# Batched T·x with residual in split fp32r: a new order of the first steps, three turns moved from TensorE to VectorE, and the first loads re-sequenced

## The chip, the cores and the metric

The kernel runs on one core of a Trainium2 chip. Times are device microseconds (us) of one execution. TensorE (PE in the profile) multiplies; VectorE (DVE), ScalarE (ACT) and GpSimd (POOL) prepare operands; SyncE (SP) and ScalarE start the DMA transfers.

## The reference

```python
# x: (8, 512, 512) fp32, itok: (8,) in 1..98, T: (100, 512, 512) fp32
Tb = T[itok - 1]
return x + jnp.einsum('bij,bjk->bik', Tb, x)
```

## The kernel before

Work is cut into 32 **units** U = 4b + n: batch b (0 to 7), block n (0 to 3) of 128 rows of the chosen matrix T. Two neighbouring units are a **pair** p; the loop on every engine runs over k = 0 to 15, one pair of units each. x of a batch is held as four row tiles, handled in two **halves** h = 2b and 2b + 1.

The product is made exact enough for fp32 from three fp32r products for each unit, 4 matmuls of 128x512 each, always in the order written out in the code of `pe`:

- `multiply_high(U)` (L420): same = TH · xH. TH and xH are T and x with the low mantissa bits dropped, cut by ScalarE (`cut_T`, `cut_T_pair` L211/L218; `cut_first_x`, `cut_x_half` L190/L199).
- `multiply_low(U)` (L431): same += TL · xL. TL is made by VectorE (L339/L345), xL by GpSimd (L278) and for batch 0 by VectorE (L310).
- `seed(U)` (L226, ScalarE) copies same, scaled, to diff; `multiply_diff(U)` (L442) then adds TD · xD. TD is made by GpSimd (L283/L291), xD by VectorE (L321) from xL and `xH_copy` (ScalarE, L205).
- `sum_up(U)` (L353, VectorE) subtracts diff from x and writes out_sb; SP stores halves of a batch.

T must be transposed first (**turned**). A block is turned either by TensorE (`turn`, L403, four 128x128 products with a unit matrix) from plain rows, or by VectorE (`turn`, L328, one STREAM_TRANSPOSE), whose block must be loaded in four pieces of 32 partitions (L148, 64 KB each) instead of one transfer (L144). Before, TensorE turns units 0 to 6 and VectorE 7 to 31. `turned` is one PSUM tile of two places, so U can be turned only when TL of U - 2 is done.

Each engine works through its list in the order of the code and waits at semaphores; nothing is scheduled at run time. DMA queues: SP issues T of batch 0, x of batch 1, T of batches 1 and 2, then in a loop T of batch b + 3 and the two stores of batch b. ScalarE issues x of batch 0 (two tiles singly, then tiles 2 and 3 together), itok, and x of batches 2 to 7. x has 4 slots, T 3, out 2: the sum of batch b + 2 waits for the stores of batch b (`stored`).

A warm-up on TensorE (`warm_up`, `rewarm`) runs until T's first block has landed.

Of the kernel before, what the change touches and what calls it, by code (L numbers as in the profile page):

```python
# [5 lines left out]
def cond_resid(nc, x, itok, T, out):  # L6
# [14 lines left out]
    N = D // P  # L21
# [7 lines left out]
    BY_PE = [N, N - 1] + [0] * (B - 2)  # L29
    FIRST_X = [(0, 1), (1, 2), (2, 4)]  # L30
    WARM, REWARM = 7, 3
# [10 lines left out]
    with ctx:  # L42
# [49 lines left out]
        def single_units(k):  # L92
            return [2, 3] if k == 0 else []

        def T_pairs(k):
            return [p for p in {0: [], 1: [2, 3]}.get(k, [k + 2]) if p < PAIRS]

        def x_halves(k):
            return [h for h in [k + 2] if h < 2 * B]
# [56 lines left out]
        def _(sp):  # L156
# [8 lines left out]
            load_T(sp, t, 0)  # L165
# [21 lines left out]
        def _(act):  # L187
# [44 lines left out]
            for done, (u, end) in zip(first_x_loaded, FIRST_X):  # L232
                act.dma_start(x_sb[0][:, u:end], x_part[0, :, u:end]).then_inc(done, 16)
            act.dma_start(itok_sb[:], itok_row).then_inc(itok_loaded, 16)
            for u in range(N):
                cut_first_x(u)
            cut_T(0)
            copy_xH_half(0)
            cut_T(1)
            copy_xH_half(1)  # L240
            for k in range(PAIRS):
                b = k // 2
                seed(2 * k)
# [10 lines left out]
                seed(2 * k + 1)
                for U in single_units(k)[1:]:
                    cut_T(U)
                for h in x_halves(k):
# [11 lines left out]
        def _(pool):  # L269
# [26 lines left out]
            for k in range(PAIRS):  # L296
                for U in single_units(k)[:1]:
                    cut_T(U)
                for h in x_halves(k):
                    cut_x_half(h)  # L300
                for U in single_units(k)[1:]:
                    cut_T(U)
                for p in T_pairs(k):
                    cut_T_pair(p)

        @block.vector
        def _(dve):
# [76 lines left out]
        def _(pe):  # L384
# [20 lines left out]

            def turn_pair(p):
                for U in (2 * p, 2 * p + 1):
                    if by_pe(U):
                        turn(U)
# [50 lines left out]
            for k in range(PAIRS):  # L460
# [4 lines left out]
                for U in single_units(k)[:1]:  # L465
                    turn(U)
                for p in T_pairs(k)[:1]:
                    if k != 2:
                        turn_pair(p)
# [29 lines left out]
```

## Time and profile before

| | us |
|---|---|
| median of 3 runs (106.63 to 107.93) | 107.25 |
| the profiled execution | 107.07 |
| its span in the trace | 105.1 |

| engine | busy us | share of the span | instructions |
|---|---|---|---|
| PE | 97.5 | 93% | 452 |
| DVE | 84.4 | 80% | 96 |
| POOL | 73.2 | 70% | 38 |
| ACT | 67.3 | 64% | 86 |

The span is the trace's own length; the time of the execution is 2.0 us longer. TensorE's granted clock is the full one (2.4 GHz) in all slices but the last. A page's share is an average over the start (0 to 29 us, where the first operands are made), a regular middle, and a tail in which VectorE has nothing left to turn.

### The profile page before, as it was taken

What the parts mean: (1) busy time and instruction counts of PE and PEld (TensorE: products, weight loads), DVE (VectorE), ACT (ScalarE), POOL (GpSimd) and SP (SyncE); (2) the same over time, 40 slices, a digit from 0 to 9 for tenths busy, and PEclk for the clock granted to TensorE, in tenths of its full rate; (3) what the DMA queues carried; (4) which work ended last, traced back from release to release, by engine and by line L of the source; (5) the groups of instructions that cost most, each with busy time, mean ns of one, the idle gap of its engine ahead of it and who ended that gap; (6) DMA issues with size and microseconds to landing.
All of it is one profiled execution on the core that took longest, in us unless ns stands there. A gap on an engine that the chain in (4) does not pass through costs nothing.

```text
span 105.1 us, 1790 instructions
## 1 busy us (share of the span) xinstructions
PE 97.5 (93%) x452; PEld 81.3 (77%) x452; DVE 84.4 (80%) x96; ACT 67.3 (64%) x86; POOL 73.2 (70%) x38
## 2 busy tenths in 40 slices
PE   4958999999699999999999999999999999999960
PEld 4947888888488887888888888888888888888840
DVE  0164764897999999999999999999999999932250
ACT  0765696777458687777777777776767777711110
POOL 2000569996989797989898998989898979830000
PEclk9999999999999999999999999999999999999997
DMA  1999999995498979996899889994799850422064
GB/s 53 291 244 425 404 262 277 335 189 117 133 278 302 360 200 245 309 389 171 215 347 359 186 204 362 262 350 119 243 291 361 327 206 0 199 112 87 0 258 141
DMA packets 19164, 25.27 MB, mean 240 GB/s; under 512 B 2131, under 2 KB 15187, under 8 KB 18259
## 3 DMA queue, kind: packets, MB, share of 16 engines
q1 hardware_dynamic: 17568, 17.18, 54.9%
q10 hardware_dynamic: 1586, 8.00, 23.4%
q8 instruction: 3, 0.05, 0.2%
q14 instruction: 7, 0.05, 0.1%
HBM read 16.78 MB, written 8.39 MB: 239 GB/s over the span
## 4 chain that ended last, share of the span: by engine, by line
PE 82%; DMA 5%; DVE 4%; ACT 2%; issue 2%; SPq 2%; DVEq 0%
PE same L420 26%; PE same L431 26%; PE diff L442 25%; DMA T_sb<-T 5%; PE turned L403 3%; SPq L158 1%; DVE TL L345 1%; DVE turned L328 1%; DVE xD L321 1%; ACT TH_r L218 1%; ACT xH_copy L205 1%; PE same L394 1%; PE diff L452 1%; PE same L452 0%; SPq L144 0%
## 5 line engine op out<-in xcount | busy, mean ns | idle before, releaser
L291 POOL TENSOR_TENSOR TD_r<-TH_r,TL 128x1024 fp32r<-128x1024 f32 x14 | 33.8, 2416 | 6.5 <-issue 5.6
L278 POOL TENSOR_TENSOR xL<-x_sb,xH 128x1024 fp32r<-128x1024 f32 x14 | 33.8, 2413 | 1.4 <-ACT xH L199 1.0
L420 PE MATMUL same<-xH,TH_r 128*128 128x512 f32 x128 | 34.6, 392 | 0.0
L442 PE MATMUL diff<-xD,TD_r 128*128 128x512 f32 x124 | 33.7, 392 | 0.9 <-DVE xD L321 0.9
L431 PE MATMUL same<-xL,TL 128*128 128x512 f32 x128 | 34.4, 390 | 0.0
L226 ACT ACTIVATE diff<-same 128x512 f32<-128x512 f32 x31 | 18.0, 582 | 20.7 <-PE same L431 13.5
L431 PEld LDWEIGHTS same<-xL,TL 128*128 128x128 f32 x128 | 24.0, 188 | 5.0
L420 PEld LDWEIGHTS same<-xH,TH_r 128*128 128x128 f32 x128 | 23.8, 188 | 5.1 <-ACT TH_r L211 0.2
L442 PEld LDWEIGHTS diff<-xD,TD_r 128*128 128x128 f32 x124 | 23.0, 188 | 6.0 <-DVE xD L321 1.3
L328 DVE STREAM_TRANSPOSE turned<-T_sb 128x512 f32<-128x512 f32 x25 | 26.4, 1108 | 0.2
L353 DVE TENSOR_TENSOR out_sb<-x_sb,diff 128x512 f32<-128x512 f32 x31 | 21.3, 687 | 6.1 <-PE diff L442 6.1
L321 DVE SCALAR_TENSOR_TENSOR xD<-xL,xH_copy 128x1024 fp32r<-128x1024 f32 x16 | 19.5, 1218 | 2.4 <-POOL xL L278 1.5
L345 DVE SCALAR_TENSOR_TENSOR TL<-TH_r,turned 128x1024 fp32r<-128x1024 f32 x14 | 17.1, 1224 | 0.7 <-ACT TH_r L218 0.7
L218 ACT ACTIVATE TH_r<-turned 128x1024 fp32r<-128x1024 f32 x14 | 14.4, 1028 | 3.9 <-POOL TD_r L291 2.2
L205 ACT ACTIVATE xH_copy<-xH 128x1024 f32<-128x1024 f32 x16 | 16.4, 1025 | 0.0
L199 ACT ACTIVATE xH<-x_sb 128x1024 fp32r<-128x1024 f32 x14 | 14.8, 1054 | 0.0
L283 POOL TENSOR_TENSOR TD_r<-TH_r,TL 128x512 fp32r<-128x512 f32 x4 | 5.2, 1304 | 11.0 <-DVE TL L339 10.1
L310 DVE TENSOR_TENSOR xL<-x_sb,xH 128x512 fp32r<-128x512 f32 x4 | 2.7, 690 | 5.8 <-ACT xH L190 5.8
L403 PEld LDWEIGHTS turned<-eye,T_sb 128*128 128x128 f32 x28 | 4.2, 206 | 2.1 <-DMA T_sb<-T 1.7
L403 PE MATMUL turned<-eye,T_sb 128*128 128x128 f32 x28 | 4.4, 285 | 1.5 <-DMA T_sb<-T 1.5
L389 PE MATMUL diff<-eye 128*128 128x128 f32 x16 | 3.6, 421 | 1.5 <-POOL eye L272 1.5
L339 DVE SCALAR_TENSOR_TENSOR TL<-TH_r,turned 128x512 fp32r<-128x512 f32 x4 | 2.7, 686 | 2.4 <-ACT TH_r L211 2.3
(20 smaller groups left out, 19.4 us busy)
## 6 DMA issues: line engine op xcount, KB each, us to landing
out<-out_sb SPq DMA_DIRECT2D x14, 512.0 KB, 5.7
T_sb<-T SPq DMA_DIRECT2D x100, 64.0 KB, 4.0
x_sb<-x ACTq DMA_DIRECT2D x6, 1024.0 KB, 6.9
T_sb<-T SPq DMA_DIRECT2D x2, 512.0 KB, 6.8
x_sb<-x SPq DMA_DIRECT2D x1, 1024.0 KB, 8.6
T_sb<-T SPq DMA_DIRECT2D x3, 256.0 KB, 5.8
x_sb<-x ACTq DMA_DIRECT2D x2, 256.0 KB, 3.8
x_sb<-x ACTq DMA_DIRECT2D x1, 512.0 KB, 4.8
```

The costliest lines, as they stand in the source:

```text
L205: nc.scalar.activation(xH_copy[:], half(xH, h).bitcast(fp32), COPY).then_inc(xH_copied, 2)
L218: nc.scalar.activation(TH_r[p % T_SETS][:], turned[:], COPY, scale=LEAN / RADIX).then_inc(TH_ready, 2)
L226: nc.scalar.activation(diff[U % 2][:], same[U % 2][:], COPY, scale=-(RADIX + 1.0)).then_inc(seeded, 1)
L278: nc.gpsimd.tensor_tensor(half(xL, h), x_sb[b % X_SLOTS][:, i:i + 2], half(xH, h).bitcast(fp32), ALU.subtract).then_inc(xL_ready, 2)
L291: nc.gpsimd.tensor_tensor(TD_r[s][:], TH_r[s][:].bitcast(fp32), TL[s][:].bitcast(fp32), ALU.subtract).then_inc(TD_ready, 2)
L321: nc.vector.scalar_tensor_tensor(half(xD, h), half(xL, h).bitcast(fp32), -RADIX, xH_copy[:], ALU.mult, ALU.add).then_inc(xD_ready, 2)
L328: nc.vector.transpose(turned[:, U % 2].rearrange("p u (m q) -> p m u q", q=Q), T_sb[b % T_SLOTS][:, n].rearrange("p (m c u) -> p m u c", c ...
L345: nc.vector.scalar_tensor_tensor(TL[s][:], TH_r[s][:].bitcast(fp32), -RADIX, turned[:], ALU.mult, ALU.add).then_inc(TL_ready, 2)
L353: nc.vector.tensor_tensor(out_sb[b % OUT_SLOTS][:, n], x_sb[b % X_SLOTS][:, n], diff[U % 2][:], ALU.subtract).then_inc(sum_ready, 1)
L420: nc.tensor.matmul(same[U % 2][:], TH_r[p][:, i, j], xH[s][:, j], start=(j == 0), stop=False)
L431: done = nc.tensor.matmul(same[U % 2][:], TL[p][:, i, j], xL[s][:, j], start=False, stop=(j == N - 1))
L442: done = nc.tensor.matmul(diff[U % 2][:], TD_r[p][:, i, j], xD[s][:, j], start=False, stop=(j == N - 1), skip_group_check=True)
```

## The change

What moves:

- **Turns.** `BY_PE` now lists units {0, 1, 2, 6}: units 3, 4 and 5 go from TensorE to VectorE. Their blocks, and T's blocks 0 and 1 of batch 1, are loaded in pieces.
- **First loads.** x's tiles 2 and 3 of batch 0 move from ScalarE's queue to SP's, behind T's first block. SP then waits until that block has landed, and only then issues T's blocks 1 and 2 in one transfer (512 KB), block 3 in four pieces, x of batch 1, and T of batches 1 and 2.
- **ScalarE.** TH of unit 0 is cut ahead of xH of tiles 2 and 3. Units 2 and 3 are cut as a pair. Both halves of xH of batch 1 are cut in k = 0. `seed(3)` comes right behind `seed(2)`.
- **VectorE.** Pairs 1 and 2 are turned and cut in k = 0, ahead of `sum_up(0)`. In k = 2, xD of half 3 and `sum_up(3)` come ahead of the turns of units 8 and 9, and nothing stands between these turns and TL of pair 4.
- **TensorE.** turn(2) follows multiply_low(0), turn(6) follows multiply_diff(2); two warm-up products fewer.

```diff
-    BY_PE = [N, N - 1] + [0] * (B - 2)
+    BY_PE = [0, 1, 2, N + 2]
-    WARM, REWARM = 7, 3
+    WARM, REWARM = 5, 3
-        def single_units(k):
-            return [2, 3] if k == 0 else []
         def T_pairs(k):
-            return [p for p in {0: [], 1: [2, 3]}.get(k, [k + 2]) if p < PAIRS]
+            return [p for p in {0: [1, 2]}.get(k, [k + 2]) if p < PAIRS]
         def x_halves(k):
+            return [h for h in {0: [2, 3], 1: []}.get(k, [k + 2]) if h < 2 * B]
+        def copied_halves(k):
             return [h for h in [k + 2] if h < 2 * B]
             if b == 0:
-                return {0: (1, 1), 1: (2, 1), 2: (N, 1)}
+                return {0: (1, 1), 1: (3, 1), 3: (N, G)}
...
             t = matrix(itok_row[0:1, 0:1])
-            load_T(sp, t, 0)
+            load_T(sp, t, 0, slice(0, 1))
+            load_first_x(sp, 2)
+
+            wait_T_loaded(sp, 0)
+            load_T(sp, t, 0, slice(1, None))
             load_x(sp, 1)
...
-            for done, (u, end) in zip(first_x_loaded, FIRST_X):
-                act.dma_start(x_sb[0][:, u:end], x_part[0, :, u:end]).then_inc(done, 16)
+            for i in range(2):
+                load_first_x(act, i)
             act.dma_start(itok_sb[:], itok_row).then_inc(itok_loaded, 16)
-            for u in range(N):
-                cut_first_x(u)
+            cut_first_x(0)
+            cut_first_x(1)
             cut_T(0)
+            cut_first_x(2)
+            cut_first_x(3)
...
                 seed(2 * k)
-                for U in single_units(k)[:1]:
-                    cut_T(U)
-                for h in x_halves(k):
+                if k == 1:
+                    seed(3)
+                for h in x_halves(k)[:1]:
                     cut_x_half(h)
                 for p in T_pairs(k)[:1]:
                     cut_T_pair(p)
...
             cut_x_half(0)
             cut_T(1)
+            turn_pair(1)
             cut_x_half(1)
-            for k in range(PAIRS):
-                for p in T_pairs(k)[:1]:
+            cut_T_pair(1)
+            turn_pair(2)
+            sum_up(0)
+            sum_up(1)
+            cut_T_pair(2)
+            for k in range(1, PAIRS):
+                if k == 2:
+
+                    cut_x_half(3)
+                    sum_up(3)
+                for p in T_pairs(k):
                     turn_pair(p)
-                for h in xD_halves(k):
-                    cut_x_half(h)
-                if k:
+                if k != 2:
+                    for h in xD_halves(k):
+                        cut_x_half(h)
+                if k > 2:
                     sum_up(2 * k - 1)
```

How the lists of two engines and a queue read, first before, then now. In brackets stand the semaphores that an instruction waits for.

VectorE, from xD of half 0 to TL of pair 3, before:

```order
L321 SCALAR_TENSOR_TENSOR xD<-xL,xH_copy 128x1024 [waits xH_copied,first_xL_ready]
L339 SCALAR_TENSOR_TENSOR TL<-TH_r,turned 128x512 [waits TH_ready]
L321 SCALAR_TENSOR_TENSOR xD<-xL,xH_copy 128x1024 [waits xH_copied,first_xL_ready]
L339 SCALAR_TENSOR_TENSOR TL<-TH_r,turned 128x512 [waits TH_ready] x2
L353 TENSOR_TENSOR out_sb<-x_sb,diff 128x512 [waits diff_ready]
L321 SCALAR_TENSOR_TENSOR xD<-xL,xH_copy 128x1024 [waits xH_copied,xL_ready]
L353 TENSOR_TENSOR out_sb<-x_sb,diff 128x512 [waits diff_ready]
L345 SCALAR_TENSOR_TENSOR TL<-TH_r,turned 128x1024 [waits TH_ready]
L328 STREAM_TRANSPOSE turned<-T_sb 128x4x4x32 [waits TL_ready,T_loaded1_3]
L353 TENSOR_TENSOR out_sb<-x_sb,diff 128x512 [waits diff_ready]
L345 SCALAR_TENSOR_TENSOR TL<-TH_r,turned 128x1024 [waits TH_ready]
```

VectorE, from TL of unit 1 on, now:

```order
L348 SCALAR_TENSOR_TENSOR TL<-TH_r,turned 128x512 [waits TH_ready]
L337 STREAM_TRANSPOSE turned<-T_sb 128x4x4x32 [waits TL_ready,T_loaded0_3]
L330 SCALAR_TENSOR_TENSOR xD<-xL,xH_copy 128x1024 [waits xH_copied,first_xL_ready]
L354 SCALAR_TENSOR_TENSOR TL<-TH_r,turned 128x1024 [waits TH_ready]
L337 STREAM_TRANSPOSE turned<-T_sb 128x4x4x32 [waits TL_ready,T_loaded1_0]
L337 STREAM_TRANSPOSE turned<-T_sb 128x4x4x32 [waits TL_ready,T_loaded1_1]
L362 TENSOR_TENSOR out_sb<-x_sb,diff 128x512 [waits diff_ready] x2
L354 SCALAR_TENSOR_TENSOR TL<-TH_r,turned 128x1024 [waits TH_ready]
L337 STREAM_TRANSPOSE turned<-T_sb 128x4x4x32 [waits TL_ready,T_loaded1_3]
L330 SCALAR_TENSOR_TENSOR xD<-xL,xH_copy 128x1024 [waits xH_copied,xL_ready]
L354 SCALAR_TENSOR_TENSOR TL<-TH_r,turned 128x1024 [waits TH_ready]
```

Three more turns stand in this stretch, and the two single cuts of units 2 and 3 have become one of a pair.

ScalarE, from the first seed to the second half of xH of batch 1 and the pairs behind it, before:

```order
L226 ACTIVATE diff<-same 128x512 [waits same_ready]
L211 ACTIVATE TH_r<-turned 128x512 [waits TL_ready,turned_by_pe]
L199 ACTIVATE xH<-x_sb 128x1024 [waits x_loaded1]
L226 ACTIVATE diff<-same 128x512 [waits same_ready]
L211 ACTIVATE TH_r<-turned 128x512 [waits TL_ready,turned_by_pe]
L205 ACTIVATE xH_copy<-xH 128x1024 [waits xD_ready,xH_ready]
L138 DMA x_sb<-x 128x2048
L226 ACTIVATE diff<-same 128x512 [waits sum_ready,same_ready]
```

and now:

```order
L235 ACTIVATE diff<-same 128x512 [waits same_ready]
L208 ACTIVATE xH<-x_sb 128x1024 [waits x_loaded1]
L227 ACTIVATE TH_r<-turned 128x1024 [waits turned_by_dve,turned_by_pe]
L235 ACTIVATE diff<-same 128x512 [waits same_ready]
L208 ACTIVATE xH<-x_sb 128x1024 [waits x_loaded1]
L214 ACTIVATE xH_copy<-xH 128x1024 [waits xD_ready,xH_ready]
L139 DMA x_sb<-x 128x2048
L227 ACTIVATE TH_r<-turned 128x1024 [waits turned_by_dve,turned_by_pe]
```

The wait for x of batch 1 (x_loaded1) now stands ahead of TH of units 2 and 3; before, TH of unit 2 was ahead of it.

SP's queue from its first transfer on, before (ISA rows set registers):

```order
L144 DMA T_sb<-T 128x512
L144 ISA
L144 DMA T_sb<-T 128x512
L144 ISA
L144 DMA T_sb<-T 128x1024
L138 DMA x_sb<-x 128x2048
L158 TENSOR_LOAD itok_sb [waits itok_loaded]
```

and now:

```order
L149 DMA T_sb<-T 128x512
L143 DMA x_sb<-x 128x1024
L149 ISA [waits T_loaded0_0]
L149 DMA T_sb<-T 128x1024
L153 ISA
L153 DMA T_sb<-T 32x4x128
L153 ISA
L153 DMA T_sb<-T 32x4x128
L153 ISA
L153 DMA T_sb<-T 32x4x128
L153 ISA
L153 DMA T_sb<-T 32x4x128
```

Next in the queue now comes x of batch 1, and then T of batch 1 with 13 transfers (6 before). In all 21 transfers stand ahead of T of batch 2, where there were 10.

## Rows read from the trace of the kernel before

**Rows 1.** Busy time by stretch (us; engine busy and instructions; granted clock; DMA share; GB/s)

```profile
30.00:40.00 10.00, 10.00 (x46) 8.22 (x45) 10.00 (x12) 7.74 (x10) 9.05 (x5) 1.00 0.94 295
```

**Rows 2.** Timeline of DVE: start, us, line, operation, output and inputs [idle before]

```profile
31.11 2.09 DVE L328 STREAM_TRANSPOSE turned<-T_sb 128x512 f32<-128x512 f32 x2
33.11 1.20 DVE L321 SCALAR_TENSOR_TENSOR xD<-xL,xH_copy 128x1024 fp32r<-128x1024 f32 x1
34.23 0.67 DVE L353 TENSOR_TENSOR out_sb<-x_sb,diff 128x512 f32<-128x512 f32 x1
34.82 1.21 DVE L345 SCALAR_TENSOR_TENSOR TL<-TH_r,turned 128x1024 fp32r<-128x1024 f32 x1
35.96 0.68 DVE L353 TENSOR_TENSOR out_sb<-x_sb,diff 128x512 f32<-128x512 f32 x1
36.55 2.09 DVE L328 STREAM_TRANSPOSE turned<-T_sb 128x512 f32<-128x512 f32 x2
38.55 1.20 DVE L321 SCALAR_TENSOR_TENSOR xD<-xL,xH_copy 128x1024 fp32r<-128x1024 f32 x1
```

**Rows 3.** Timeline of PE at the end of the start, and two periods later

```profile
28.92 0.73 PE L442 MATMUL diff<-xD,TD_r 128*128 128x512 f32 x2 [0.91 <-DVE xD L321]
...
39.48 1.08 PE L442 MATMUL diff<-xD,TD_r 128*128 128x512 f32 x4
```

**Rows 4.** Chain that ended last, in order of time (start, us, what)

```profile
16.96 0.91 PE same L431 x4
17.88 0.96 PE turned L403 x8
...
27.75 1.12 DVE xD L321
```

**Rows 5.** Timeline of all engines at the start

```profile
2.79 1.47 SPq L144 DMA_DIRECT2D T_sb<-T  x3
...
4.31 0.63 ACT L190 ACTIVATE xH<-x_sb 128x512 fp32r<-128x512 f32 x1 [0.33 <-DMA x_sb<-x]
...
8.28 0.75 PE L403 MATMUL turned<-eye,T_sb 128*128 128x128 f32 x4 [1.54 <-DMA T_sb<-T]
...
9.07 0.60 ACT L211 ACTIVATE TH_r<-turned 128x512 fp32r<-128x512 f32 x1 [1.40 <-PE turned L403]
...
9.72 1.20 PE L420 MATMUL same<-xH,TH_r 128*128 128x512 f32 x4
```

**Rows 6.** Busy time by stretch, as rows 1, in two early stretches

```profile
4.00:6.00 2.00, 2.00 (x16) 2.00 (x15) 0.77 (x2) 1.26 (x2) 0.00 (x0) 1.00 1.07 342
...
8.00:13.00 5.00, 4.70 (x28) 4.13 (x29) 3.07 (x4) 3.05 (x4) 1.47 (x2) 1.00 1.01 415
```

**Rows 7.** DMA issues of the page: size, count, median us to landing

```profile
x_sb<-x ACTq DMA_DIRECT2D x6, 1024.0 KB, 6.9
...
x_sb<-x SPq DMA_DIRECT2D x1, 1024.0 KB, 8.6
...
x_sb<-x ACTq DMA_DIRECT2D x2, 256.0 KB, 3.8
```

**Rows 8.** T_sb on SP's queue, 25.3 to 27.2 us: four 64 KB pieces

```profile
DMA to landing us min/median/max: 1.9/2.0/2.1
```

**Rows 9.** Timeline of DVE and ACT, 18 to 28 us

```profile
18.86 1.22 DVE L321 SCALAR_TENSOR_TENSOR xD<-xL,xH_copy 128x1024 fp32r<-128x1024 f32 x1 [1.49 <-POOL xL L278]
...
23.19 1.03 ACT L218 ACTIVATE TH_r<-turned 128x1024 fp32r<-128x1024 f32 x1
...
24.32 1.22 DVE L345 SCALAR_TENSOR_TENSOR TL<-TH_r,turned 128x1024 fp32r<-128x1024 f32 x1 [0.67 <-ACT TH_r L218]
...
25.65 2.11 DVE L328 STREAM_TRANSPOSE turned<-T_sb 128x512 f32<-128x512 f32 x2
```

**Rows 10.** out_sb on SP's queue, 29 to 30.5 us: the first two stores

```profile
L153 SPq DMA_DIRECT2D out<-out_sb x2: 423/448/473, 29.3 to 29.8; - x2
...
DMA to landing us min/median/max: 6.8/7.3/7.7
```

More of the change, by code:

```diff
@@ L104, in by_pe @@
         def by_pe(U):
-            return U % N < BY_PE[U // N]
+            return U in BY_PE
         def turns_by_pe(U):
@@ L121, in T_transfers @@
             if b == 0:
-                return {0: (1, 1), 1: (2, 1), 2: (N, 1)}
-            pe = BY_PE[b]
-            return {n: (min(n + 2, pe), 1) for n in range(0, pe, 2)} | {n: (n + 1, G) for n in range(pe, N)}
+                return {0: (1, 1), 1: (3, 1), 3: (N, G)}
+            return {n: (n + 1, 1 if by_pe(b * N + n) else G) for n in range(N)}
         def wait_T_loaded(eng, U):
@@ L138, in load_x, with load_first_x, load_T @@
             eng.dma_start(x_sb[b % X_SLOTS][:, tiles], x_part[b, :, tiles]).then_inc(x_loaded[b % X_SLOTS], 16)
-        def load_T(eng, t, b):
+        def load_first_x(eng, i):
+            u, end = FIRST_X[i]
+            eng.dma_start(x_sb[0][:, u:end], x_part[0, :, u:end]).then_inc(first_x_loaded[i], 16)
+        def load_T(eng, t, b, blocks=slice(None)):
             s = b % T_SLOTS
-            for n, (end, pieces) in T_transfers(b).items():
+            for n, (end, pieces) in list(T_transfers(b).items())[blocks]:
                 if pieces == 1:
@@ L253, in _ @@
                     load_x(act, b + 2)
[L254 to L257, printed above, removed]
+                if k != 1:
+                    seed(2 * k + 1)
+                for h in x_halves(k)[1:]:
+                    cut_x_half(h)
+                for h in copied_halves(k):
                     copy_xH_half(h)
+                if k == 0:
+                    load_x(act, 2)
                 for p in T_pairs(k)[1:]:
                     cut_T_pair(p)
-                if k == 0:
-                    load_x(act, 2)
             act.wait_ge(sum_ready, (B - 1) * N + 2)
@@ L296, in _ @@
             for k in range(PAIRS):
-                for U in single_units(k)[:1]:
-                    cut_T(U)
-                for h in x_halves(k):
-                    cut_x_half(h)
[L301 to L304, printed above, removed]
+                for i in range(2):
+                    for h in x_halves(k)[i:i + 1]:
+                        cut_x_half(h)
+                    for p in T_pairs(k)[i:i + 1]:
+                        cut_T_pair(p)
         @block.vector
@@ L354, in sum_up @@
                                         ALU.subtract).then_inc(sum_ready, 1)
-            for u in range(N):
-                first_xL(u)
+            first_xL(0)
+            first_xL(1)
             cut_T(0)
+            first_xL(2)
+            first_xL(3)
             cut_x_half(0)
             cut_T(1)
+            turn_pair(1)
             cut_x_half(1)
-            for k in range(PAIRS):
-                for p in T_pairs(k)[:1]:
+            cut_T_pair(1)
[8 more added lines that the diff above has]
+                for p in T_pairs(k):
                     turn_pair(p)
-                for h in xD_halves(k):
-                    cut_x_half(h)
-                if k:
+                if k != 2:
+                    for h in xD_halves(k):
+                        cut_x_half(h)
+                if k > 2:
                     sum_up(2 * k - 1)
-                for U in single_units(k):
-                    cut_T(U)
-                for p in T_pairs(k)[:1]:
+                for p in T_pairs(k):
                     cut_T_pair(p)
-                for p in T_pairs(k)[1:]:
-                    turn_pair(p)
                 sum_up(2 * k)
-                for p in T_pairs(k)[1:]:
-                    cut_T_pair(p)
             for i, cols in enumerate(HALVES):
@@ L404, in turn @@
                 done.then_inc(turned_by_pe, 1)
[L406 to L409, printed above, removed]
             def multiply_high(U):
@@ L464, in _ @@
                 multiply_low(2 * k)
[L465 to L469, printed above, removed]
                 if k:
                     multiply_diff(2 * k - 1)
-                if k == 2:
-                    turn_pair(T_pairs(k)[0])
+                else:
+                    turn(2)
                 multiply_high(2 * k + 1)
                 multiply_low(2 * k + 1)
-                for U in single_units(k)[1:]:
-                    turn(U)
                 multiply_diff(2 * k)
-                for p in T_pairs(k)[1:]:
-                    turn_pair(p)
+                if k == 1:
+                    turn(6)
             multiply_last_diff(UNITS - 1)
```

## The prediction

> **What bounds the kernel now.** I read the page's engine shares first, then the busy time by stretch, then the timelines of VectorE and TensorE where they touch. From 30 us on both TensorE and VectorE are busy for all of the stretch: 10.00 of 10 us each, with ScalarE at 7.74 and GpSimd at 9.05 [rows 1]. So the page's 80% for VectorE misleads: in the middle it is as full as TensorE. Its period shows it. Between starts, two turns take 33.11 - 31.11 = 2.00, xD 1.12, a sum 0.59, TL of a pair 1.14, a sum 0.59, together 36.55 - 31.11 = 5.44 us a pair, without idle time in brackets [rows 2]. TensorE needs 24 matmuls a pair, six groups of 0.91 (the low group of unit 2, from 16.96 to 17.88, is one) or 5.44 to 5.5 us [rows 4]. The two run side by side at one pace, and neither can catch up on the other.
>
> Which of the two is late at the start of this middle then sets the end. It is VectorE: at 28.92 TensorE has waited 0.91 us for VectorE's xD [rows 3], which the chain gives as 27.75 + 1.12 [rows 4]. Two periods on, the same meeting has hardly any slack: xD of half 5 is done at 38.55 + 1.20 = 39.75 [rows 2], and TensorE asks for it at its third matmul of the group from 39.48, at 39.48 + 2 x 0.227 = 39.93 [rows 3]: 0.18 us. So my yardstick is the start of VectorE's turn of unit 10, 31.11 us before [rows 2]. Whatever it moves later by, less about 0.2, the end moves later; the tail is not touched.
>
> **The first loads.** T's first block, issued at 2.79, let the turn start at 8.28 [rows 5]. The 512 KB of x that now stand behind it passed at 342 GB/s [rows 6], which is 1.5 us, so I take 6.7 us for its landing. From both sides: a 256 KB load took 3.8 at the start [rows 7], which gives 6.6; a 64 KB piece with a free queue took 2.0 [rows 8], and 192 KB more at 342 GB/s 0.6, which gives 5.4; no gain gives 8.2. The two warm-up products less cost nothing, since TensorE waited 1.54 us behind them [rows 5].
>
> From the landing to `multiply_high(0)` it is 9.72 - 8.28 = 1.44 us, of which TH begins at +0.79 and takes 0.60 [rows 5]. So TH is cut at 7.5 to 8.1 and TensorE multiplies from 8.2. x's second half follows T's block in the same queue and lands at about 6.7 + 1.5 = 8.2; its two cuts (0.6 each, [rows 5]) end at 9.4, so TensorE waits some 0.5 us inside this group.
>
> SP waits for T's block and issues blocks 1 and 2 at about 6.85. With 1.85 us of fixed time (2.0 less 64 KB at 415 GB/s, [rows 6, 8]) and 512 KB at 415 GB/s, 1.25, they land at 9.95. Turn 1 stands at 10.0, TL of unit 1 at 11.6 to 12.2 (VectorE has xD of half 0 before it), VectorE's new turn 3 at 12.3 to 13.3, xD of half 1 to 14.5. The pieces of block 3, half a us apart (as the stores are, [rows 10]), are all in by 11.
>
> x of batch 1, issued at 4.3 before, now goes out behind the wait and seven transfers (T's block, the half of x, blocks 1 and 2, four pieces), at about 9.4. Fixed 1.85 and 1 MB at 415 GB/s, 2.53, give 4.4 and a landing at 13.8. This is the least certain number. On SP's queue it took 8.6, and 1 MB on ScalarE's queue takes 6.9 in the median [rows 7]; both had other transfers ahead or beside them. I take 4.4, because only small pieces are ahead and all else stands behind it. ScalarE waits for it, cuts xH (as long as its TH of 1.03, [rows 9]) until 14.8, and only then TH of units 2 and 3, until 15.8. VectorE, ready at 14.5, waits 1.3 us and starts TL of pair 1 at 15.85. Of the 1.3 us, only what x's late arrival causes could be won: TH could start once turn 3 is done.
>
> The Trainium skill (DMA: Bandwidth & Descriptors, Anatomy of one DMA) fits 2.0 us and the bytes at 436 GB/s to another issue path; as an estimate that is 4.4 us for 1 MB. The trace agrees for a lone piece and disagrees by 2.5 us for the median load of x; by the first the sum below stands, by the second it is 2.5 us more, the rival of late loads.
>
> **VectorE from there to turn 10.** It has one long wait left, and this list, counted from start to start: TL of pairs 1 to 4, 4 x 1.14; turns 4, 5, 7, 8 and 9, 5 x 1.00; xD of halves 2 and 3, 2 x 1.12; the sums of units 0 to 4, 5 x 0.59 [rows 2]. Sum: 4.56 + 5.00 + 2.24 + 2.95 = 14.75. A turn right behind a TL waits for its result: 25.65 - 24.32 = 1.33 and not 1.14 [rows 9], twice, 0.4. And in k = 2 nothing now stands between turns 8, 9 and TL of pair 4, where xD stood: TH needs the end of turn 9 (0.09 behind its slot), 0.04, 1.03 on ScalarE [rows 9], 0.04: 1.2 us idle. With 0.15 for hand-overs, 16.5 us: turn 10 at 32.35, 1.25 later than 31.11.
>
> Why does the work not fit where it did? VectorE gets three turns more, 3.0 us, for 3 x 0.48 = 1.4 us off TensorE (eight products 0.96, [rows 4]). It had idle time for them, such as 1.49 us ahead of xD and 0.67 ahead of TL [rows 9], and gains 1.5 us by the earlier T; but new waits of 1.3 and 1.2 eat this.
>
> The Trainium skill (VectorE: DVE Perf Modes, The three transpose paths) gives 390 ns on TensorE and 311 on VectorE for one 128x128 bf16 block. By those figures four such blocks favour VectorE and the trade is a gain of its own. The rows on fp32 say 0.48 against 1.00 us, and these decide.
>
> **The sum.** 107.07 (span 105.1 and 2.0 around it) + 1.25 - 0.2 = 108.1 us. The profiled run is 0.18 below the median 107.25. TensorE's saved 1.4 us count for nothing here, as it would wait for VectorE by that much more.
>
> **The rivals.**
> *TensorE stays the bound (faster).* If VectorE kept pace, TensorE's own list decides. TH of pair 1 at 15.85 lets the high group of unit 2 start where it did (16.05 before, 0.91 ahead of the low group's 16.96, [rows 4]); the two turns behind its low group are gone, 0.96 less 0.15 for TL of that pair; and the 0.91 us wait at 28.92 [rows 3] goes. 107.07 - 0.8 - 0.9 = 105.4. For it: shares of 93% and 80%. Against it: 10.00 of 10 us. It decides alone if turn 10 starts by 29.6 (31.11 - 1.7 + 0.2), and gives over 1% if by 30.4. Chance 0.12.
> *The first loads come sooner, VectorE late by little.* With T's block at 5.4 to 6.3 and SP's wait over as early, the list moves up by 0.4 to 1.3, or the 1.3 us wait shrinks by up to 0.8: 106.8 to 107.7. Chance 0.21.
> *x and T of batch 1 come late.* x at the median 6.9 instead of 4.4 moves ScalarE's TH and VectorE behind it 1:1: 110.6. For it: both rows of 1 MB loads are above 4.4 [rows 7]. Against it: those queued. Chance 0.15.
> *The stores hold VectorE.* SP issued its first stores at 29.3 and 29.8; 11 more transfers ahead at 0.5 make it 34.8 and 35.3, and landing takes 7.3, up to 7.7 [rows 10]: 43.0. Sum 8, the first in a used slot, stood at 35.96 + 5.44 = 41.4 and now at 42.65. Beyond 42.65 each us counts once: 108.5 at 43.0. Chance 0.06.
> The forecast itself, 107.6 to 109.0, has 0.46.
>
> A change that does nothing is no rival, since three instructions change engine.
>
> **How the numbers follow.** 1% is about what a measurement of this kernel can tell from no change: 106.2 and 108.3 are the bounds around 107.25. Faster: the first rival and a bit of the second, 0.14. Same: the rest of the second, and somewhat under half of the forecast, 0.40. Slower: the rest of the forecast, the late loads and the stores, 0.46. The range leaves out the first rival below and the far end of late loads above: 106.7 to 110.2.
>
> **What would show each step.** Turn 0 near 6.75 and not 8.28. The load of x of batch 1 landing 4.4 us after its issue, and ScalarE's xH waiting for it. VectorE's TL of pair 1 near 15.85 with about 1.3 us idle before it on TH. An idle time of 1.2 us before VectorE's TL of pair 4. VectorE's turn 10 near 32.35, full stretches from there, and TensorE waiting for xD or a seed some 1 to 3 us in all between 28 and 42. I am wrong if turn 10 starts before 31.1, or if TensorE has no waits behind 20 us, or if VectorE has idle time in the middle.

## The result

| | before | changed |
|---|---|---|
| median, us | 107.51 (10 runs, 106.63 to 109.25) | 113.7 (10 runs, 111.95 to 119.26) |
| profiled execution, us | 107.07 | 112.91 |
| its span, us | 105.1 | 110.9 |
| start of VectorE's turn 10 | 31.11 | 36.86 |

The changed kernel is slower: ratio 1.049, 95% interval 1.042 to 1.055. Both kernels have a second, slower state in some executions; the ratios here and below compare the others alone, while the medians are over all. The forecast was 108.1, and the measured time is above its range of 106.7 to 110.2. The profiled execution is 5.84 us longer than before's; turn 10 starts 5.75 us later. So the question is what happened ahead of turn 10.

Timeline of VectorE in the changed kernel (columns as in [rows 2]), from TL of unit 0 to turn 10:

```profile
8.01 0.69 DVE L348 SCALAR_TENSOR_TENSOR TL<-TH_r,turned 128x512 fp32r<-128x512 f32 x1 [2.06 <-ACT TH_r L220]
8.63 2.37 DVE L319 TENSOR_TENSOR xL<-x_sb,xH 128x512 fp32r<-128x512 f32 x2
10.92 1.21 DVE L330 SCALAR_TENSOR_TENSOR xD<-xL,xH_copy 128x1024 fp32r<-128x1024 f32 x1
12.96 0.69 DVE L348 SCALAR_TENSOR_TENSOR TL<-TH_r,turned 128x512 fp32r<-128x512 f32 x1 [0.83 <-ACT TH_r L220]
13.75 1.13 DVE L337 STREAM_TRANSPOSE turned<-T_sb 128x512 f32<-128x512 f32 x1
14.79 1.20 DVE L330 SCALAR_TENSOR_TENSOR xD<-xL,xH_copy 128x1024 fp32r<-128x1024 f32 x1
19.92 1.22 DVE L354 SCALAR_TENSOR_TENSOR TL<-TH_r,turned 128x1024 fp32r<-128x1024 f32 x1 [3.93 <-ACT TH_r L227]
...
31.77 2.07 DVE L337 STREAM_TRANSPOSE turned<-T_sb 128x512 f32<-128x512 f32 x2
35.13 1.22 DVE L354 SCALAR_TENSOR_TENSOR TL<-TH_r,turned 128x1024 fp32r<-128x1024 f32 x1 [1.28 <-ACT TH_r L227]
```

VectorE waits 3.93 us for ScalarE's TH of units 2 and 3, and 1.28 us in k = 2. ScalarE and SP in the same timeline:

```profile
6.71 0.34 SPq L149 DMA_DIRECT2D T_sb<-T  x1
7.24 1.84 SPq L153 DMA_DIRECT2D T_sb<-T  x4
...
7.96 1.15 ACT L199 ACTIVATE xH<-x_sb 128x512 fp32r<-128x512 f32 x2
...
9.12 0.43 SPq L139 DMA_DIRECT2D x_sb<-x  x1
...
17.85 1.06 ACT L208 ACTIVATE xH<-x_sb 128x1024 fp32r<-128x1024 f32 x1 [3.41 <-DMA x_sb<-x]
18.81 1.00 ACT L227 ACTIVATE TH_r<-turned 128x1024 fp32r<-128x1024 f32 x1
```

TH stands behind xH, and xH behind the load of x of batch 1: issued at 9.12, landed at 17.77. The chain that ended last (columns as in [rows 4]) runs through the same place:

```profile
9.12 8.65 DMA x_sb<-x
17.85 1.06 ACT xH L208
```

The page's DMA issues, as [rows 7]:

```profile
x_sb<-x ACTq DMA_DIRECT2D x6, 1024.0 KB, 5.9
x_sb<-x SPq DMA_DIRECT2D x1, 1024.0 KB, 8.6
...
x_sb<-x SPq DMA_DIRECT2D x1, 512.0 KB, 4.7
T_sb<-T SPq DMA_DIRECT2D x1, 512.0 KB, 4.8
```

TensorE waits where VectorE and the loads are late (timeline of PE):

```profile
11.55 0.75 PE L419 MATMUL turned<-eye,T_sb 128*128 128x128 f32 x4 [1.88 <-DMA T_sb<-T]
...
19.96 1.15 PE L431 MATMUL same<-xH,TH_r 128*128 128x512 f32 x4 [1.98 <-ACT TH_r L227]
...
41.31 0.73 PE L442 MATMUL same<-xL,TL 128*128 128x512 f32 x2 [0.46 <-POOL xL L290]
...
45.60 0.73 PE L453 MATMUL diff<-xD,TD_r 128*128 128x512 f32 x2 [0.36 <-DVE xD L330]
```

Busy time by stretch (columns as in [rows 1]). The first rows show VectorE idle in most of 15 to 20 us, the last shows it full from 40 to 90, where TensorE is not quite:

```profile
10.00:15.00 5.00, 3.45 (x14) 2.92 (x15) 4.06 (x5) 2.13 (x4) 1.72 (x2) 0.74 0.92 289
15.00:20.00 5.00, 3.02 (x13) 2.15 (x11) 1.07 (x2) 2.15 (x3) 0.95 (x2) 0.92 0.73 175
...
40.00:90.00 50.00, 49.17 (x216) 39.80 (x215) 50.00 (x57) 37.22 (x47) 44.24 (x19) 1.00 0.92 281
```

### The profile page after: what moved, and what is told of

Its sections match the earlier page's. It is cut to its first block, busy times and chain, and to the rows that moved or that the text cites. A ratio compares the mean times of both kernels' runs of the same rounds, so it can differ in the third digit from the quotient of the medians.

```text
span 110.9 us, 1790 instructions
## 1 busy us (share of the span) xinstructions
PE 99.4 (90%) x436; PEld 80.1 (72%) x436; DVE 88.2 (80%) x98; ACT 67.2 (61%) x85; POOL 73.2 (66%) x37
## 4 chain that ended last, share of the span: by engine, by line
PE 62%; DVE 12%; DMA 11%; issue 5%; SPq 3%; ACT 3%; DVEq 0%; ACTq 0%
PE diff L453 21%; PE same L442 21%; PE same L431 20%; DMA x_sb<-x 8%; DMA T_sb<-T 3%; DVE TL L354 3%; DVE xD L330 3%; DVE turned L337 3%; ACT TH_r L227 2%; DVE out_sb L362 1%; SPq L153 1%; SPq L163 1%; ACT xH L208 1%; SPq L149 1%; DVE out_sb L396 1%
## 5 line engine op out<-in xcount | busy, mean ns | idle before, releaser
L303 POOL TENSOR_TENSOR TD_r<-TH_r,TL 128x1024 fp32r<-128x1024 f32 x15 | 36.2, 2412 | 9.6 <-issue 8.5
L431 PE MATMUL same<-xH,TH_r 128*128 128x512 f32 x128 | 35.8, 400 | 2.0 <-ACT TH_r L227 2.0
L337 DVE STREAM_TRANSPOSE turned<-T_sb 128x512 f32<-128x512 f32 x28 | 29.7, 1109 | 0.3
L354 DVE SCALAR_TENSOR_TENSOR TL<-TH_r,turned 128x1024 fp32r<-128x1024 f32 x15 | 18.5, 1231 | 5.4 <-ACT TH_r L227 5.2
L227 ACT ACTIVATE TH_r<-turned 128x1024 fp32r<-128x1024 f32 x15 | 15.4, 1027 | 8.7 <-POOL TD_r L303 3.5
L295 POOL TENSOR_TENSOR TD_r<-TH_r,TL 128x512 fp32r<-128x512 f32 x2 | 2.9, 1472 | 10.6 <-DVE TL L348 10.6
L319 DVE TENSOR_TENSOR xL<-x_sb,xH 128x512 fp32r<-128x512 f32 x4 | 3.7, 956 | 4.7 <-ACT xH L199 4.7
L419 PE MATMUL turned<-eye,T_sb 128*128 128x128 f32 x16 | 3.2, 330 | 1.9 <-DMA T_sb<-T 1.9
L419 PEld LDWEIGHTS turned<-eye,T_sb 128*128 128x128 f32 x16 | 2.6, 213 | 2.8 <-DMA T_sb<-T 2.4
L405 PEld LDWEIGHTS diff<-eye 128*128 128x128 f32 x16 | 3.5, 330 | 1.5 <-POOL eye L284 1.5
```

The lines of the kernel that those rows point to most:

```text
L227: nc.scalar.activation(TH_r[p % T_SETS][:], turned[:], COPY, scale=LEAN / RADIX).then_inc(TH_ready, 2)
L303: nc.gpsimd.tensor_tensor(TD_r[s][:], TH_r[s][:].bitcast(fp32), TL[s][:].bitcast(fp32), ALU.subtract).then_inc(TD_ready, 2)
L337: nc.vector.transpose(turned[:, U % 2].rearrange("p u (m q) -> p m u q", q=Q), T_sb[b % T_SLOTS][:, n].rearrange("p (m c u) -> p m u c", c ...
L354: nc.vector.scalar_tensor_tensor(TL[s][:], TH_r[s][:].bitcast(fp32), -RADIX, turned[:], ALU.mult, ALU.add).then_inc(TL_ready, 2)
L431: nc.tensor.matmul(same[U % 2][:], TH_r[p][:, i, j], xH[s][:, j], start=(j == 0), stop=False)
```

## The experiments

Each was run beside the kernel before, and its ratio is to that. "x lands" is x of batch 1, with its time from issue in brackets; TL(1) and turn 10 are starts on VectorE; "rest" is the profiled time less the start of turn 10. The two columns of times are the profiled execution and the median.

| kernel | T's block 0 lands | x lands | TL(1) | turn 10 | profiled | rest | median |
|---|---|---|---|---|---|---|---|
| before | 8.24 | 12.95 (8.6) | – | 31.11 | 107.07 | 75.96 | 107.5 |
| changed | 6.55 | 17.77 (8.65) | 19.92 | 36.86 | 112.91 | 76.05 | 113.7 |
| old loads | 8.17 | 14.98 (8.9) | 17.38 | 34.32 | 110.32 | 76.00 | 110.4 |
| loads only | 7.05 | 16.10 (8.0) | – | 32.74 | 108.51 | 75.77 | 110.1 |
| loads only, no wait | 7.73 | 15.42 (10.2) | – | 32.28 | 108.38 | 76.10 | 109.2 |
| no wait on SP | 8.63 | 18.08 (10.4) | 20.23 | 37.19 | 113.23 | 76.04 | 112.6 |
| x ahead of block 3 | 7.49 | 15.59 (7.6) | 19.17 | 36.13 | 112.91 | 76.78 | 113.8 |
| x in two halves | 7.77 | 14.46 (6.1), 17.88 (7.1) | 18.23 | 38.56 | 119.90 | 81.34 | 116.6 |
| x on ScalarE's queue | 8.00 | 17.74 (8.5) | 20.75 | 37.72 | 113.74 | 76.02 | 113.7 |
| T of batch 1 behind x | 6.97 | 14.80 (5.3) | 16.95 | 38.38 | 115.59 | 77.21 | 116.2 |
| TH first | 7.37 | 16.15 (6.2) | 17.07 | 34.44 | 115.62 | 81.18 | 115.1 |
| TH first, old loads | 8.46 | 15.39 (9.4) | 17.29 | 34.28 | 110.31 | 76.03 | 110.1 |
| k = 2 in the old order | 7.83 | 17.80 (7.4) | 19.95 | 36.54 | 115.13 | 78.59 | 113.5 |
| turns 4, 5 by TensorE | 7.22 | 15.91 (6.1) | 18.07 | 35.45 | 111.36 | 75.91 | 111.8 |
| GpSimd held back | 7.04 | 17.24 (7.6) | 19.40 | 37.04 | 112.96 | 75.92 | 113.2 |
| unit 7 by TensorE (on before) | 8.36 | 12.94 (8.6) | – | 31.59 | 108.15 | 76.56 | 107.8 |

"Rest" is 75.8 to 76.1 in ten of sixteen kernels: that is the prediction's yardstick, confirmed. In five of the others VectorE waits again behind turn 10, for the stores (below), and without these waits it is 75.6 to 76.2; in the last kernel of the table 0.4 us of the surplus lies outside the span.

**The old loads** (x's second half back on ScalarE's queue, no wait on SP; turns and orders as changed):

```diff
-            load_T(sp, t, 0, slice(0, 1))
-            load_first_x(sp, 2)
-            wait_T_loaded(sp, 0)
-            load_T(sp, t, 0, slice(1, None))
+            load_T(sp, t, 0)
             load_x(sp, 1)
...
-            for i in range(2):
+            for i in range(3):
                 load_first_x(act, i)
```

> The changed kernel with x's second half back on ScalarE's queue and no wait on SP, so only the engines' orders, the turns and T's pieces are new. If the loads are the main cost: about 108.5 to 110 (T's first block at 8.2 again, x of batch 1 at 13 to 14). If the turns moved to VectorE and the new orders are the main cost whatever the loads do: 112 to 113.

110.38, ratio 1.031 (1.025 to 1.036). More than half of the loss, 3.2 of 5.75 us at turn 10, remains without the new loads.

**The loads only** (the kernel before, with the new first loads and the wait), and the same without the line of the wait:

```diff
-            load_T(sp, t, 0)
+            load_T(sp, t, 0, slice(0, 1))
+            load_first_x(sp, 2)
+
+            wait_T_loaded(sp, 0)
+            load_T(sp, t, 0, slice(1, None))
...
-            for done, (u, end) in zip(first_x_loaded, FIRST_X):
-                act.dma_start(x_sb[0][:, u:end], x_part[0, :, u:end]).then_inc(done, 16)
+            for i in range(2):
+                load_first_x(act, i)
```

> The kernel before with the new order of the first loads alone (x's second half behind T's first block on SP, SP waiting for that block; engines, turns and pieces as before). Theory (what costs is that x of batch 1 is issued late and its landing holds ScalarE, GpSimd and VectorE): x of batch 1 goes out at about 9 and not 4.3, lands at 15 to 16 and not 12.95, VectorE's turn 10 starts 1 to 2.5 us later than 31.1, and the time rises to 108 to 109.5. Rival (the earlier T gains as much as x of batch 1 loses): 106.5 to 107.2.

> As the run with the new loads alone, but without SP's wait: x's second half behind T's first block, all else of SP's list at once. Theory: x of batch 1 lands as before, near 13, and T's first block 0.5 to 1.5 us sooner, but VectorE's chain hangs on x of batch 1, so 106.5 to 107.1, no change to be told. Rival (x's second half on SP's queue delays T's blocks 1 to 3 and x of batch 1 behind it): 107.5 to 108.5.

Ratios 1.028 (1.021 to 1.035) and 1.010 (1.004 to 1.016). The loads cost time on their own: T's block 0 is 0.5 to 1.2 us sooner, x of batch 1 lands 2.5 to 3.2 us later. The profiled execution with the wait, 108.51, is the shortest of its four, and the others took 110.07 to 111.02; what these lose beyond turn 10's 1.6 us is open.

**No wait on SP** in the changed kernel:

```diff
-            wait_T_loaded(sp, 0)
```

> The changed kernel without SP's wait for T's first block. Theory A (late issue of x of batch 1 is what costs): all of SP's list goes out 2.6 us sooner, x of batch 1 lands at about 13.5 to 15, T's blocks 1 and 2 at about 9, and the time falls by 2.5 to 4 us to 109 to 110.4. Rival C (the wait keeps T's first block and x's second half free of other transfers): the first block lands later than 6.55 by up to 1.5 us and eats half of that gain, 111 to 112.

1.049 (1.041 to 1.056), as with the wait. T's first block lands 2.1 us later; x goes out 1.4 us sooner and takes 1.7 us longer. So without the wait this kernel wins nothing; in the pair above, with the old turns and orders, the wait did cost (1.028 against 1.010).

**x of batch 1 ahead of T's block 3**:

```diff
-            load_T(sp, t, 0, slice(1, None))
+            load_T(sp, t, 0, slice(1, 2))
             load_x(sp, 1)
+            load_T(sp, t, 0, slice(2, None))
```

> The changed kernel with x of batch 1 issued ahead of the four pieces of T's block 3 instead of behind them. Theory A (x of batch 1 lands 4 us later than taken, ScalarE's TH of pair 1 stands behind its wait, VectorE moves 1:1): x of batch 1 is issued 2.0 us sooner (at 7.2), lands at 13 to 15.5, TL of pair 1 starts 2 to 4 us sooner than 19.92, and the time falls from 112.9 to 109 to 111. Theory B (the transfer is slow because of what is in flight beside it, T's pieces behind it, not because of when it is issued): it still lands at about 17.5 and the time stays within 1 us of the changed kernel's.

1.053 (1.045 to 1.060). x goes out 1.1 us sooner and lands 2.2 us sooner, but the wait only changes its place; VectorE's timeline has it ahead of turn 3:

```profile
16.82 1.11 DVE L338 STREAM_TRANSPOSE turned<-T_sb 128x512 f32<-128x512 f32 x1 [2.49 <-DMA T_sb<-T]
...
19.17 1.22 DVE L355 SCALAR_TENSOR_TENSOR TL<-TH_r,turned 128x1024 fp32r<-128x1024 f32 x1
```

**x in two halves**, the first ahead of block 3:

```diff
-            load_T(sp, t, 0, slice(1, None))
-            load_x(sp, 1)
+            load_T(sp, t, 0, slice(1, 2))
+            sp.dma_start(x_sb[1][:, 0:2], x_part[1, :, 0:2]).then_inc(x1_loaded[0], 16)
+            load_T(sp, t, 0, slice(2, None))
+            sp.dma_start(x_sb[1][:, 2:4], x_part[1, :, 2:4]).then_inc(x1_loaded[1], 16)
...
```

> The changed kernel with x of batch 1 loaded in two halves, the first ahead of T's block 3 and the second behind it, each with its own semaphore. ScalarE's TH of pair 1 waits for the first half only. Theory (TL of pair 1 starts 2.15 us behind what ScalarE waits for, and the time is the start of VectorE's turn 10 plus 76 us): the first half lands at 13 to 15, TL of pair 1 starts at 16 to 17.5, turn 10 at 33 to 34.5, the time is 109 to 110.5. Rival (T's block 3 is then as late, or the second half): 112 or more.

116.6 (111.97 to 119.9). The halves land at 14.46 and 17.88; block 3's pieces are late again (turn 3 waits 1.67 us), and turn 7 waits 3.48 us for T of batch 1. The profiled execution is the longest of the four; it also waits 5.26 us for the stores (below).

**T of batch 1 behind x**: what makes the load of x long? Here SP issues nothing more until x has landed.

```diff
             load_x(sp, 1)
+            sp.wait_ge(x_loaded[1], 16)
             sp.wait_ge(itok_loaded, 16)
```

> The changed kernel with one more wait on SP: T of batch 1 is not issued until x of batch 1 has landed, so that nothing that SP issues can share the DMA engines with x's last microseconds. Theory 'the transfers issued behind x take its bandwidth': x, issued at about 9.1 to 9.6, lands within 5.0 to 5.5 us, at about 14.5, instead of 6.2 to 8.65 us. Rival 'what stands ahead of x (blocks 1 and 2, block 3) sets it': it still takes 6.5 us or more. Either way T of batch 1 comes later than now, its first pieces 4 us behind x's landing, so the turns of units 4 and 5 move to about 18.5 or later and the time stays at 111 to 114.

```profile
9.54 0.43 SPq L139 DMA_DIRECT2D x_sb<-x  x1
...
14.88 1.06 ACT L209 ACTIVATE xH<-x_sb 128x1024 fp32r<-128x1024 f32 x1 [0.72 <-DMA x_sb<-x]
15.85 1.00 ACT L228 ACTIVATE TH_r<-turned 128x1024 fp32r<-128x1024 f32 x1
...
16.95 1.22 DVE L355 SCALAR_TENSOR_TENSOR TL<-TH_r,turned 128x1024 fp32r<-128x1024 f32 x1 [1.21 <-ACT TH_r L228]
...
22.29 2.06 DVE L338 STREAM_TRANSPOSE turned<-T_sb 128x512 f32<-128x512 f32 x2 [4.12 <-DMA T_sb<-T]
```

x takes 5.26 us, and its 16 parts, one for each DMA engine, end within 0.6 us of each other; in the changed kernel 14 were in by 15.22 and the last two at 17.53 and 17.77. The other profiles with these loads and T of batch 1 behind x have 6.1 to 7.6 us (four kernels). 5.26 is below all five, and was expected, so it speaks for the transfers issued behind x as what stretches it. It is one profile, and among the five the same transfers stretched x by very different amounts; why is open. The idle time ahead of TL is now 1.21 us, where the prediction had 1.3. The time is worse all the same, 1.084 (1.075 to 1.093), because T of batch 1 is late (4.12 us).

**x on ScalarE's queue**, issued at the same time:

```diff
             load_T(sp, t, 0, slice(1, None))
-            load_x(sp, 1)
...
             cut_first_x(3)
+            load_x(act, 1)
```

> The changed kernel with x of batch 1 issued by ScalarE, behind xH of tile 3 (at about 9.1, the time at which SP issues it now), so it stands in another queue and T of batch 1 goes out 0.45 us sooner on SP. Theory 'the DMA engines are shared by all that is issued, whatever the queue': x still takes 6.5 to 8.7 us, TL of pair 1 stays at about 19, the time at 112 to 113.5. Rival 'place in SP's queue makes it late': 4.4 to 5.5 us, TL of pair 1 at 16 to 17, the time 109 to 110.

8.46 us from issue to landing, 1.059 (1.051 to 1.066). A queue of its own does not shorten the load. TL(1) at 20.75 is not held by x here: block 3's pieces, now in flight together with x, are late, and turn 3 waits 3.61 us for them.

**TH first**: TH of units 2 and 3 ahead of xH of batch 1 (and TD ahead of xL on GpSimd), with the new loads and with the old:

```diff
                 seed(2 * k)
-                for h in x_halves(k)[:1]:
-                    cut_x_half(h)
+                if k:
+                    for h in x_halves(k)[:1]:
+                        cut_x_half(h)
                 for p in T_pairs(k)[:1]:
                     cut_T_pair(p)
...
-                for h in x_halves(k)[1:]:
+                for h in x_halves(k)[min(k, 1):]:
                     cut_x_half(h)
...
```

> The changed kernel with ScalarE's TH of units 2 and 3 ahead of xH of half 2 (and GpSimd's TD of that pair ahead of xL of half 2); the loads are unchanged. Theory 'the wait for x of batch 1 stands ahead of TH and holds VectorE's list': x lands at 17.8 as before, but TL of pair 1 starts at about 16.0 instead of 19.92, VectorE's list runs on from there, turn 10 starts at 33 to 34 and the time is 109 to 110. Rival 'x's late landing holds the list wherever TH stands' (through xL and xD of batch 1 and T's pieces behind x in SP's queue): TL of pair 1 is early, but turn 10 stays at 36 to 37 and the time at 112 to 113, with VectorE's waits now at the turns of units 4 and 5 or at xD of half 2.

> The same edit on top of the old first loads (x's second half on ScalarE's queue, no wait on SP): x of batch 1 then lands at about 15, and TL of pair 1 stood at 17.38 with TH behind xH. If TH alone holds VectorE, TL of pair 1 goes to 16.2 to 16.7 (turn 3 and xD of half 1 end there), turn 10 to 33.3 and the time to 109.3; if x of batch 1 holds it further down, the time stays at 110.4. In neither case below the kernel before (107.3), since the three turns and TL of units 2, 3 keep VectorE busy with 3 us more ahead of turn 10.

TL(1) no longer waits for x in either. With the new loads turn 10 goes from 36.86 to 34.44. With the old loads it stays at 34.28, ratio 1.027 (1.022 to 1.032): there VectorE's list is unbroken from 10.12 on but for the 1.29 us in k = 2, so 34.3 is what the list itself takes when T's first block lands at 8.46. In the profiled execution of the first, the gain is lost again behind turn 10, where a sum waits for the stores of two batches earlier. It is one of its longer ones; the shortest, without a profile, took 111.03, near the 110.4 that turn 10 and 76.0 give. The second row is of the kernel with x in two halves:

```profile
71.77 0.69 DVE L369 TENSOR_TENSOR out_sb<-x_sb,diff 128x512 f32<-128x512 f32 x1 [5.16 <-DMA out<-out_sb]
```

```profile
86.96 0.69 DVE L368 TENSOR_TENSOR out_sb<-x_sb,diff 128x512 f32<-128x512 f32 x1 [4.84 <-DMA out<-out_sb]
```

Such waits (0.3 to 5.2 us each) stand in the profiles of five of the ten kernels that have the new loads and the wait on SP, and in none of the six others. The stores wait in SP's queue: it issues 16 pieces of T ahead of each batch's stores, and in the first of the two kernels one such group took

```profile
65.30 9.88 SPq L153 DMA_DIRECT2D T_sb<-T  x16
```

Two periods of VectorE are 10.88 us, so SP has hardly time left to catch up once it is late (argued from these two numbers; no run changes SP's list in the middle). The profiled execution of the changed kernel has no such wait, though its first stores went out at 36.63; that they explain its longer executions, up to 119.26, is likely and not shown.

**k = 2 in the old order** on VectorE (xD and the sum between turns 8, 9 and TL of pair 4):

```diff
-                if k == 2:
-                    cut_x_half(3)
-                    sum_up(3)
                 for p in T_pairs(k):
                     turn_pair(p)
-                if k != 2:
-                    for h in xD_halves(k):
-                        cut_x_half(h)
-                if k > 2:
+                for h in xD_halves(k):
+                    cut_x_half(h)
+                if k > 1:
                     sum_up(2 * k - 1)
```

> The changed kernel with VectorE's order of k = 2 as before (turns 8 and 9, xD of half 3, sum 3, TL of pair 4). Theory VectorE-bound: its idle 1.28 us ahead of TL of pair 4 goes, turn 10 starts 1.2 us sooner, and the time falls by about 1.2 us to 111.7. Rival: TensorE then waits for xD of half 3 in the diff of unit 4 and gives it back, time as the changed kernel, 112.9 or up to 0.5 more.

In the profile, one of the two longer executions (115.13, with 2.44 us for the stores), the wait of 1.28 us is gone, but TL(1) to turn 10 takes 16.59 instead of 16.94: only 0.35 us is won, since waits of 0.83 and 0.37 us come up elsewhere in the list. The two shorter executions took 111.76 and 111.81, the 111.7 that was expected. Ratio 1.042 (1.035 to 1.050) against the changed kernel's 1.049 (1.042 to 1.055): the intervals overlap, and what this order costs is not shown.

**Turns 4 and 5 by TensorE**:

```diff
-    BY_PE = [0, 1, 2, N + 2]
+    BY_PE = [0, 1, 2, N, N + 1, N + 2]
...
                 multiply_low(2 * k)
+                if k == 1:
+                    turn(4)
+                    turn(5)
```

> The changed kernel with the turns of units 4 and 5 back on TensorE (behind the low group of unit 2, as before) and their blocks loaded as one transfer each. Theory VectorE-bound: VectorE loses 2.0 us of turns between TL of pairs 1 and 2, TensorE gains 0.96; turn 10 starts up to 2 us sooner for the same start of TL of pair 1, and eight fewer pieces stand around x of batch 1: 109.5 to 111. Rival TensorE-bound: 113 to 114, 1 us more than the changed kernel.

111.8, 1.042 (1.033 to 1.050). TL(1) to turn 10 does not get shorter (17.4 us): two turns less, but VectorE waits 2.58 us for TensorE's diff at a sum. Placed there, the turns only swap who waits; turn 10 is 1.4 us sooner because x landed at 15.91 and TL(1) starts 1.85 us sooner.

**GpSimd held back**, and a step the other way on the kernel before, **unit 7 by TensorE**:

```diff
+            pool.wait_ge(first_xL_ready, N)
             cut_T(0)
```

```diff
-    BY_PE = [N, N - 1] + [0] * (B - 2)
+    BY_PE = [N, N] + [0] * (B - 2)
```

> The changed kernel with GpSimd's first TD held until VectorE has made all four first xL tiles, so that the two never run a product of two SBUF tiles side by side in the start. Theory 'the two engines slow each other': xL of tile 3 takes 0.69 again instead of about 1.7, xD of half 0 starts 1 us sooner. The time stays within 0.5% of the changed kernel's 113.7, since that 1 us lies ahead of the wait for x of batch 1, which lands at 17.8 in either. Rival 'xL of tile 3 is slow by itself': it still takes 1.7.

> The kernel before, with the step opposite to the change: unit 7 too is turned by TensorE instead of VectorE. By 'time is the start of VectorE's turn 10 plus 76.0', one turn of 1.03 us leaves VectorE's list, the wait of 0.91 of TensorE on xD goes, and TensorE gets 0.48 more: turn 10 at about 30.1 and 106.2. Rival 'TensorE is the bound at that place': turn 10 at 31.1 to 31.6 and 107 to 107.5.

The first: xL of tile 3 takes 0.69 again, and the time is 113.2. The second: 107.8, ratio 1.004 (1.000 to 1.008), no gain. Turn 10 starts at 31.59, not at 30.1: TensorE turns units 6 and 7 only at 22.47, and TL of pair 3 waits 1.46 us for it. A shorter list helps only if what feeds it is not later. No kernel tried beats the one before.

## Why the prediction was wrong

**The bound and the yardstick: right.** VectorE is full from turn 10 on, and the time follows turn 10 one to one. The small deduction of 0.2 us was not there: +5.75 at turn 10 became +5.84. TensorE waited 1.59 and 0.46 us between 28 and 42, inside the 1 to 3 us given.

**Landing of T's first block, 6.7: right, by luck.** 6.55 in the profile of the changed kernel, but 6.97 to 8.00 in nine others where x's second half stands behind it and SP waits. x's second half, 8.2: xH of it began at 7.96, right.

**T's blocks 1 and 2, 3.1 us from issue to landing: wrong.** It took 4.8; turn 1 stood at 11.55 and not at 10.0, and turn 3 at 13.75 and not at 12.3. xD of half 1 ended at 15.99, not at 14.5. This was hidden behind the next item, but takes away most of the room: with x on time TL of pair 1 would still start at about 16.0 (an estimate from the end of xD).

**x of batch 1, 4.4 us from issue to landing: the step that failed.** Issue 9.12 (9.4 predicted), 8.65 us instead of 4.4, landing 17.77 (13.8). The sum took the lone piece of [rows 8] and a bandwidth as its price, "because only small pieces are ahead and all else stands behind it". What stands behind seems to count too: 5.26 us with nothing issued behind it, and even this is 0.9 above the term; 6.1 to 8.65 with T of batch 1 behind it (five kernels), 8.46 from another queue. And [rows 7] had the very transfer, 1 MB on SP's queue, at 8.6. From the landing on, all goes as worked out: xH and TH, TL(1) 2.15 us later (2.05 predicted), and the same 2.15 in the kernels without the wait, with the old k = 2 and with T behind x.

**VectorE from TL(1) to turn 10, 16.5: right.** 16.94, and 16.94 to 16.99 in five more kernels (more where further waits stand in it); the idle time in k = 2, 1.2, was 1.28.

**The accounts.** 112.91 - 108.1 = 4.81 us: TL(1) 19.92 - 15.85 = 4.07, the list 0.44, the missing deduction and what lies behind turn 10 0.29. Of the 4.07, the load is 4.25, the earlier issue -0.28, and 0.1 xH and TH. This is how the forecast missed, not what x alone costs: with the wait for x taken away (TH first) turn 10 came 2.42 us sooner, because T's blocks and VectorE's own list then hold TL(1) at 17.07.

**The rivals.** "Slower" was the likeliest class (0.46), and the direction was right. "x and T of batch 1 come late" was the right rival and had 0.15. Its mechanism and its 1:1 rule hold; with 8.65 in place of 6.9 it gives 108.1 + 4.25 = 112.4. Its price stopped at ScalarE's median and left out the 8.6 of the same row group, so the range ended at 110.2. "The first loads come sooner" did not happen: T's block landed at 6.55 and not by 6.3. "The stores hold VectorE" did not decide in the profiled execution, but shows in five other kernels. "TensorE stays the bound" is excluded by its own sign: turn 10 stood at 36.86 and not by 30.4, and TensorE waited 1.98, 1.59, 0.46 and 0.36 us from 17 us on. The Trainium skill (DMA: Bandwidth & Descriptors, Anatomy of one DMA) fits 2.0 us and the bytes at 436 GB/s for another issue path, which as an estimate is 4.4 us for 1 MB. The runs do not agree: with nothing issued behind the load they are 0.9 us above it (5.26), with others in flight up to 6.0 above; the measurement decides.

**Could the change have won?** Not by its loads alone. With the wait for x gone and the old loads (TH first, old loads), VectorE's list still reaches turn 10 3.2 us later. It starts 0.42 us later there (TL of unit 0 at 10.12, before 9.70) and takes 24.16 us instead of 21.41. Three turns more are 3.0 us. The prediction did not count the second addition: ScalarE now cuts TH of unit 0 ahead of xH of tiles 2 and 3, so VectorE's xL of these tiles moved from ahead of TL of unit 0, where it filled idle time, to behind it, and takes 2.3 us there. VectorE's timeline before, then with TH first and the old loads:

```profile
7.18 1.29 DVE L310 TENSOR_TENSOR xL<-x_sb,xH 128x512 fp32r<-128x512 f32 x2 [0.57 <-ACT xH L190]
9.70 0.69 DVE L339 SCALAR_TENSOR_TENSOR TL<-TH_r,turned 128x512 fp32r<-128x512 f32 x1 [1.23 <-ACT TH_r L211]
```

```profile
10.12 0.69 DVE L351 SCALAR_TENSOR_TENSOR TL<-TH_r,turned 128x512 fp32r<-128x512 f32 x1 [3.89 <-ACT TH_r L216]
10.73 2.38 DVE L322 TENSOR_TENSOR xL<-x_sb,xH 128x512 fp32r<-128x512 f32 x2
```

Against these 5.3 us, VectorE's waits on this stretch fell from 4.0 to 1.29 us. In the changed kernel this xL is hidden, since TL of unit 1 waits for T's block 1. No run has the old place of xL with the new turns.

## What to carry to other kernels

Price a large load by what is in flight beside and behind it, not by its bytes and a clean bandwidth; if the profile has that very transfer, its measured time is at least an end of the range. Here moving a small urgent load ahead paid 0.2 to 1.7 us at its landing (with the wait), and the large load behind it landed later, by 3.2 us in the kernel with the loads only; look at who waits for those that are delayed. Where two engines run at one pace, moving work from one to the other costs its full length on the receiver, unless its idle time lies where the work goes. A new order can also push work that used to fill a wait to behind it.

## What the runs showed of the hardware

**Two engines on SBUF operands slow each other.** VectorE's xL of tile 3 (two SBUF inputs) took 1.76 us instead of 0.69 while GpSimd ran TD of unit 0; GpSimd took 1.66 instead of 1.28. Held back until VectorE is done (GpSimd held back), in VectorE's timeline:

```profile
9.10 1.29 DVE L320 TENSOR_TENSOR xL<-x_sb,xH 128x512 fp32r<-128x512 f32 x2
```

against 2.37 us for the same two in the changed kernel. The Trainium skill (Advanced Engine Details and Errata, GPSIMD Details) says that GpSimd shares a read and a write interface with VectorE, in conflict with VectorE instructions that have two SBUF inputs; the runs agree, and the price here is 1.07 us on VectorE.

**TensorE's granted clock.** In the profile of the changed kernel it was at its lower level (1.2 GHz) from 12.4 to 15.8 us, after TensorE had waited 1.88 us for T's block 1: the stretch 10 to 15 has 0.74, the kernel before 1.00 throughout that stretch, and the groups of four matmuls from 12.05 and 14.33 take 1.77 and 1.84 us; the like groups before took 1.18 and 1.17. VectorE's wait for x covered this loss here. What brings the lower level is not shown: with x ahead of block 3 TensorE waited 1.71 and 2.42 us in the start, and the granted clock stayed at its upper level (2.4 GHz) until the tail.
